# Attention's values produced with tokens on partitions instead of channels on partitions and a turn

**Profiler page.** The page is one execution under the profiler, slowest core; times in us unless marked ns, Lnnn a source line. Parts: engine busy times, 40 slices in busy tenths (PEclk is TensorE's granted clock), DMA queues, the critical chain, the costliest instruction groups (busy, mean ns, idle before and its releaser), DMA issues. The chain is left out here.

```text
span 2795.6 us, 37927 instructions
## 1 busy us (share of the span) xinstructions
PE 2567.2 (92%) x13348; PEld 2052.6 (73%) x13348; DVE 2018.7 (72%) x2855; ACT 1765.7 (63%) x3564; POOL 1073.9 (38%) x711
## 2 busy tenths in 40 slices
PE   3699999999999999999999997499989999999996
PEld 1477777877777777777787775388767888888874
DVE  2187787777777778778777877464478787787776
ACT  3475676676676667667667654799445555555554
POOL 1265466456446546536545643200321111101102
PEclk8799999999999999999999999699999999999998
DMA  1442443343343334333334321433101111001000
GB/s 51 140 134 91 120 139 97 112 142 97 108 139 94 124 123 116 121 104 112 121 112 135 105 94 53 139 116 102 56 23 38 38 38 38 16 23 38 16 1 30
DMA packets 168570, 244.59 MB, mean 87 GB/s; under 512 B 47672, under 2 KB 115392, under 8 KB 158016
## 3 DMA queue, kind: packets, MB, share of 16 engines
q1 hardware_dynamic: 168384, 242.18, 27.9%
HBM read 236.89 MB, written 5.25 MB: 87 GB/s over the span
## 5 line engine op out<-in xcount | busy, mean ns | idle before, releaser
L856 POOL TENSOR_TENSOR in_wl<-ring,in_wh 128x512 fp32r<-128x512 f32 x288 | 422.8, 1470 | 626.3 <-ACT in_wh L752 625.9
L112 PE MATMUL mb<-xh,in_wh 128*128 128x512 f32 x1152 | 480.4, 417 | 34.6 <-POOL in_wl L856 33.1
L920 DVE SCALAR_TENSOR_TENSOR tmp<-mb,cw,tmp 128x511 f32<-128x511 f32 (+2 forms) x480 | 357.5, 748 | 182.3 <-ACT tmp L798 170.3
L114 PE MATMUL mb<-xh,in_wl 128*128 128x512 f32 x1152 | 457.8, 397 | 0.0
L113 PE MATMUL mb<-xl,in_wh 128*128 128x512 f32 x1152 | 456.0, 396 | 0.0
L762 ACT ACTIVATE mix<-mix,msmall 128x128 f32<-128x128 f32 x1024 | 306.1, 388 | 49.0 <-DMA mix<-decay_rows 49.0
L798 ACT ACTIVATE tmp<-mb,cw 128x512 f32<-128x512 f32 x160 | 124.6, 779 | 279.3 <-PE mb L114 279.3
L112 PEld LDWEIGHTS mb<-xh,in_wh 128*128 128x128 f32 x1152 | 217.9, 189 | 89.4 <-issue 46.7
L114 PEld LDWEIGHTS mb<-xh,in_wl 128*128 128x128 f32 x1152 | 217.9, 189 | 53.3
L113 PEld LDWEIGHTS mb<-xl,in_wh 128*128 128x128 f32 x1152 | 218.4, 190 | 46.6 <-issue 3.6
L2011 ACT ACTIVATE sc<-sc,nb 128x256 f32<-128x256 f32 (+1 forms) x256 | 120.2, 471 | 161.1 <-DVE nb L1852 161.1
(11 more groups left out here) (238 smaller groups left out, 6001.1 us busy)
## 6 DMA issues: line engine op xcount, KB each, us to landing
ring<-in_w_in SPq DMA_DIRECT2D x288, 256.0 KB, 4.1
mix<-decay_rows SPq DMA_DIRECT2D x64, 1024.0 KB, 5.6
tmp<-exp_rows SPq DMA_DIRECT2D x96, 256.0 KB, 4.0
wraw<-in_w_out SPq DMA_DIRECT2D x64, 256.0 KB, 4.3
wqkv<-in_w_qkv SPq DMA_DIRECT2D x8, 1536.0 KB, 6.4
q<-in_codes SPq DMA_DIRECT2D x14, 768.0 KB, 6.6
am<-in_scales SPq DMA_DIRECT2D x28, 384.0 KB, 4.7
wo<-in_w_o SPq DMA_DIRECT2D x8, 1024.0 KB, 4.8
```

What stands on the lines that cost most here:

```text
L112: pe.matmul(out, lh, rh, start=start, stop=False)
L114: return pe.matmul(out, ll, rh, start=False, stop=stop)
L856: pool.tensor_tensor(wl[:, it % 2, :], ring[:, it % RING, :], plain(wh[:, it % 2, :]), ALU.subtract).then_inc(w_low, 1)
L920: ins = dve.scalar_tensor_tensor(out=tmp[:, n % TMP, a:], in0=step_bank[n % 4][:, 0:512 - a], scalar=cw[:, n, TAPS - 1 - a:TAPS - a], in1= ...
```

**Old kernel.**

| | us |
|---|---|
| median of three runs | 2794.62 (2792.22 to 2794.63) |
| the profiled execution, and its span | 2797.4, span 2795.6 |
| TensorE busy, whole span | 2567.2 (92%) |
| TensorE / weight loads / VectorE / ScalarE / GpSimd busy, 2150 to 2700 us (550 us) | 550.0 / 458.3 / 442.5 / 304.9 / 81.1 |
| transposes of vT (L1707), 64 of 128 columns, summed durations | 9.6 |
| copies into vT on ScalarE (L1995), 16 of them | 0.60 each |

**Reference program.**

```python
def _L1_attn_ref(x, wq, wk, wv, wo):          # 32 query heads, 8 key/value heads, HEAD_DIM 128
    q = (x @ wq).reshape(B, S, N_Q_HEADS, HEAD_DIM)
    k = (x @ wk).reshape(B, S, N_KV_HEADS, HEAD_DIM)
    v = (x @ wv).reshape(B, S, N_KV_HEADS, HEAD_DIM)
    q, k = _rope(q, pos), _rope(k, pos)
    qg = q.reshape(B, S, N_KV_HEADS, G, HEAD_DIM)
    scores = jnp.einsum('bqhgd,bshd->bhgqs', qg, k) * sm_scale
    ...   # causal mask and a window of 128 keys
    attn = jax.nn.softmax(scores, axis=-1)
    out = jnp.einsum('bhgqs,bshd->bqhgd', attn, v).reshape(B, S, N_Q_HEADS * HEAD_DIM)
    return out @ wo
```

**Patch.** The values' weights become the moving operand and the activations the stationary one: for each of a half's four token tiles and four chunks, one split product of 128 columns. The result has tokens on partitions at once. vT, its copy, the four transposes, and the item that held them go; each half has six items in place of seven.

```diff
@@ project / turn_values (TensorE)
-            last.then_inc(vt_mm if h == VT else proj, 1)
-
-        def turn_values(u):
-
-            pe.wait_ge(vt_moved, u + 1)
-            pe.wait_ge(sind, 2 * OWN * (u + 1))
+            last.then_inc(proj, 1)
+
+        def values(u):
+
+            j, b = u // B, u % B
+            pe.wait_ge(wq_low, (OWN + 1) * j + OWN + 1)
+            pe.wait_ge(sind, 2 * (OWN * u + OWN - 1))
             for t in range(BT_):
-                last = pe.transpose(bank_of(u, VV)[:, t * P:(t + 1) * P], vT[:, t * P:(t + 1) * P], k.ident[:, :])
-            last.then_inc(v_turned, 1)
+                ts = slice((b * BT_ + t) * P, (b * BT_ + t + 1) * P)
+                for c in range(KD):
+                    last = product(pe, bank_of(u, OWN)[:, t * P:(t + 1) * P], (xh[:, c, ts], xl[:, c, ts]),
+                                   (wh[:, OWN, c, :], wl[:, OWN, c, :]), c == 0, c == KD - 1)
+            last.then_inc(v_mm, 1)
@@ the order of the items
-        return (s + 1) // BT_ + 1, ((0,), (1, 2), (3, 4), (VT, VV))[(s + 1) % BT_]
+        return (s + 1) // BT_ + 1, ((0,), (1, 2), (3, 4), (OWN,))[(s + 1) % BT_]
@@ ScalarE
-        def copy_values(u):
-
-            if u >= HALVES:
-                return
-            act.wait_ge(vt_mm, u + 1)
-            if u:
-                act.wait_ge(v_turned, u)
-            act.activation(vT[:, :], bank_of(u, VT), ACT.Copy).then_inc(vt_moved, 1)
-
```

More of the change, by code:

```diff
@@ L1300, in second_half @@
         vl = sb("vl", [P, NT, HD], F32R)
-        vT = sb("vT", [P, S])
         sc = sb("sc", [P, 2, QG, 2 * P])
@@ L1327, in second_half @@
     OWN = 1 + QG
-    VT, VV = OWN, OWN + 1
-    ITEMS = OWN + 2
+    ITEMS = OWN + 1
     HALVES = KVH * B
@@ L1333, in second_half @@
     TAIL = STEPS - NT + 4
-    (wqk_in, wo_in, table_in, proj, vt_mm, vt_moved, v_turned, v_moved, cosd, sind, roped, sc_mm, masked, maxed, nb_s, exp_s,
+    (wqk_in, wo_in, table_in, proj, v_mm, v_moved, cosd, sind, roped, sc_mm, masked, maxed, nb_s, exp_s,
      rec_s, norm_s, p_turned, p_moved, pv_mm, o_moved, o_low, out_mm, acc_s, wq_high, wq_low, wo_high, wo_low, v_low,
      p_low) = map(k.sem, (
-         "wqk_in", "wo_head_in", "rope_in", "qk_projected", "v_done", "v_copied", "v_turned", "v_moved", "cos_done", "sin_done",
+         "wqk_in", "wo_head_in", "rope_in", "qk_projected", "v_done", "v_moved", "cos_done", "sin_done",
          "roped", "score_done", "score_masked", "score_max", "max_scaled", "score_exp", "sum_inverse",
@@ L1691, in project @@
             if h == 0 and u:
-                pe.wait_ge(vt_moved, u)
+                pe.wait_ge(sind, 2 * OWN * u)
             if h == 1 and u:
@@ L1699, in project @@
                                c == 0, c == KD - 1)
-            last.then_inc(vt_mm if h == VT else proj, 1)
-        def turn_values(u):
-            pe.wait_ge(vt_moved, u + 1)
-            pe.wait_ge(sind, 2 * OWN * (u + 1))
-            for t in range(BT_):
-                last = pe.transpose(bank_of(u, VV)[:, t * P:(t + 1) * P], vT[:, t * P:(t + 1) * P], k.ident[:, :])
-            last.then_inc(v_turned, 1)
+            last.then_inc(proj, 1)
[3 more added lines that the diff above has]
+            pe.wait_ge(sind, 2 * (OWN * u + OWN - 1))
+            for t in range(BT_):
+                ts = slice((b * BT_ + t) * P, (b * BT_ + t + 1) * P)
[3 more added lines that the diff above has]
+            last.then_inc(v_mm, 1)
         def item(u, n):
             if u < HALVES:
-                (turn_values(u) if n == VV else project(u, n))
+                (values(u) if n == OWN else project(u, n))
         def scores(s):
@@ L1829, in low_values @@
             dve.wait_ge(v_moved, u + 1)
-            dve.tensor_tensor(vl[:, b * BT_:(b + 1) * BT_, :], bank_of(u, VV).rearrange("p (t d) -> p t d", d=HD),
+            dve.tensor_tensor(vl[:, b * BT_:(b + 1) * BT_, :], bank_of(u, OWN).rearrange("p (t d) -> p t d", d=HD),
                               plain(vh[:, b * BT_:(b + 1) * BT_, :]), ALU.subtract).then_inc(v_low, 1)
@@ L1923, in _ @@
                 low_probs(s)
-            if items[0] == VT:
+            if items[0] == OWN:
                 low_values(u)
@@ L1976, in own_high @@
             if j:
-                act.wait_ge(*((proj, OWN * (B * j - 1) + h + 1) if h < OWN else (vt_mm, B * j)))
+                act.wait_ge(*((proj, OWN * (B * j - 1) + h + 1) if h < OWN else (v_mm, B * j)))
             act.activation(wh[:, h, :, :], wqkv[:, h, :, :], ACT.Copy).then_inc(wq_high, 1)
@@ L2001, in move_values @@
             b = u % B
-            act.wait_ge(v_turned, u + 1)
-            act.activation(vh[:, b * BT_:(b + 1) * BT_, :], bank_of(u, VV).rearrange("p (t d) -> p t d", d=HD),
+            act.wait_ge(v_mm, u + 1)
+            act.activation(vh[:, b * BT_:(b + 1) * BT_, :], bank_of(u, OWN).rearrange("p (t d) -> p t d", d=HD),
                            ACT.Copy).then_inc(v_moved, 1)
@@ L2072, in _ @@
                 n2.norm(act, t + 2)
-        copy_values(0)
         move_values(0)
@@ L2093, in _ @@
                 if t == 3:
-                    own_high(j + 1, VT)
-            if items[0] == VT:
-                copy_values(u)
+                    own_high(j + 1, OWN)
             if s + 1 < STEPS:
```

**Forecast.** TensorE was taken to bound the attention: 5.3 us added against 3.2 removed per half, 33 us for 16 halves, about 32 with part of the first hidden, gave 2827 us. The stated prediction was 2828 us, range 2818 to 2914.

**Effect.** Slower: a run takes 1.2% more time than it did.

The changed kernel takes 2827.97 us (median; 2825.4 to 2829.67, four runs), the kernel before 2794.62 us (2792.22 to 2794.9, four runs). The ratio is 1.012 with a 95% interval of 1.0103 to 1.0138: slower by 33 us. The profiled executions have spans of 2825.3 and 2795.6 us, 29.7 us apart; that is the difference that the two traces can explain.

A forecast was written before the change was run, and what follows sets the result against it.

The forecast's parts named there:

- What bounds the kernel there: In the attention, TensorE is busy for all 550 us from 2150 to 2700 us, so its added time counts nearly one for one.
- ScalarE's saved copies: In the attention, the copy that ScalarE no longer makes was claimed to be worth nothing.
- The price of a short fp32r matmul: In the values' products, each 128-column matmul was estimated at 0.11 us, set by its weight load; 48 cost 5.3 us.
- The sum: Over the values of 16 halves: 5.3 us added against 3.2 removed per half, 33 us in all, about 32 after hiding.
- part of the first half's 2.1 us: The first half's values are made before the steady stretch, which may hide part of their 2.0 to 2.1 us.
- The rival inside "slower": In the values, a short fp32r matmul costs two records, 0.22 us; 7.4 us more per half, near 2912 us; three in ten.
- The way to end faster: In the values, short fp32r loads pipeline below 0.06 us, 48 cost 2.8 us, kernel 2788 us; chance of faster 0.03.

**Why the prediction was right.**

**What bounds the kernel there: right.** The forecast was that TensorE is saturated in the attention, so that its added time is the kernel's. It is busy for all 550 us from 2150 to 2700 us in both kernels at a granted clock of 1.00, the stage from the first to the last scores grew by 29.6 us, and the spans differ by 29.7 us. That ScalarE's saved copies would be worth nothing was right but for a trifle: there had been 16 of 0.60 us, and TensorE had waited for one of them, for 0.7 us.

**The price of a short fp32r matmul: right, and it is the main cause of the outcome.** The forecast was 0.11 us for 128 columns, set by the load of a stationary operand of 128 columns, taken from two loads that started 0.11 us apart and from transposes at 0.11 us. Measured: 0.112 us. The values' 48 matmuls of a half stream as many columns in all as the 12 they replace, but each brings a load, and the load takes longer than the streaming under it. (The 12 had loads too, hidden under streaming at 0.233 us each.) That it is the load was tested: with 64 stationary columns in place of 128 (half of the tokens' values left out), the same number of matmuls and the same streamed columns, the distance fell to 0.060 us and the kernel to 2789.76 us, below the 2795.96 us of the kernel before beside it; with 256 streamed columns in place of 128 it rose only to 0.119 us; with 64 streamed columns it stayed at 0.11 us as long as the clock was high. What the runs leave open is whether part of the price lies with the partitions written, which halve together with the stationary columns. The Trainium skill, in "TensorE: Matmul & The Clock Gate", section "LDWEIGHTS (loading the stationary operand)", gives the load of P columns as about P / 1.2 ns. An estimate from that is 107 ns for 128 columns and 53 for 64. These traces come near it, with 112 and 60 ns from start to start, where the 60 may be set by the 128 streamed columns instead.

**The sum: right.** Forecast were 5.3 us against 3.2 us per half, 32 to 33 us in all and 2828 us. Measured were 2.1 us per half and 2827.97 us. The 2.1 us stand in the traces too, where one half follows the next after 44.43 us in place of 42.33. That the total fits this closely is partly luck: the medians lie 33.4 us apart and the two traces 29.7, as single executions of one kernel differ by some us (by 4.3 in the changed kernel's four, by 6.6 in thirteen of the kernel before). The forecast let part of the first half's 2.1 us be hidden; about 1.0 us of it shows, and a relief that the forecast did not name makes up for it: TensorE's wait for VectorE's part of the attention output was 2.9 us before and 1.1 after.

**The rival inside "slower": refuted.** It gave a short fp32r matmul the price of a plain fp32 product, two records or 0.22 us, and the kernel 2912 us, with three chances in ten. The fp32r matmul left one record and took 0.112 us. The trace of the kernel before would have allowed fewer chances: nothing in it showed two records for an fp32r operand, and it held the price of a record at both widths. Its plain fp32 products in the state space mixer, all of 128 streamed columns, cost 0.111 us a record with 128 stationary columns and 0.059 with 64. So the price went with the width of the stationary operand there already. The range up to 2914 us was that wide for this alone.

**The way to end faster: refuted.** It needed loads under 0.06 us. Even 64-column loads came only to 0.060.

**The new layout is not what costs.** With the old layout kept and only the 12 matmuls cut into 48, the kernel took 2838.3 us, 42 us over before and more than the whole change. The layout gives back about 9 us; the cut that it needs takes more.

**What to carry to other kernels.**

Turning a product round to save a transpose changes how many matmuls there are, because the other operand's width is now what is streamed. Count matmuls, not columns: in fp32r with 128 stationary columns each cost 0.112 us at 128 streamed columns, 0.119 at 256 and 0.233 at 512. So at 128 columns the load of the stationary operand is the price, and near 256 load and streaming are even. 48 matmuls at 0.112 us, 5.4 us, were dearer than 12 at 0.233 us and four transposes at 0.11 us, 3.2 us. And a price that no row has can be bounded from its parts: the closest distance of two weight loads, 0.11 us, gave this one to within 2%.

**What was not expected of the hardware.**

Less work made the kernel slower. With 64 columns streamed in place of 128 it took 2874.84 us instead of 2827.97. In its values TensorE's granted clock fell from 1.00 to 0.51 (from the 2.4 GHz to the 1.2 GHz level) part of the way through 48 matmuls with a weight load each, and the distance of their starts went from 0.11 to 0.21 us. It did so in all sixteen halves, after 31 to 46 of the 48 matmuls. TensorE's record showed no idle time: it was busy for 3.20 us of 3.20 ahead of the fall. With 128 columns in the same place the clock stayed at 1.00 over the whole item, and the values of no half took more than 5.50 us. With 128 streamed and 64 stationary columns the distance stayed at 0.060 us. The Trainium skill, in "TensorE: Matmul & The Clock Gate", section "What's actually happening", says that a monitor sets the clock by how busy the array has been of late. A fall in the middle of a run of matmuls whose pace the loads set does not contradict it, though TensorE's record shows no idle time; no run here shows what the monitor counts.
